# GpSimd's column additions behind the maxima, ScalarE's far sums behind the first two pairs of copies

### Which function is being tuned?

```python
S = S + jnp.eye(n)
Rf = S / jnp.clip(S.sum(axis=1, keepdims=True), 1e-12)
Rb = S / jnp.clip(S.sum(axis=0), 1e-12)[:, None]
Xf, Xb, Xa = (X, X, X)
for s in range(STEPS):
    logits = Xa @ W1 @ W2 @ (Xa @ W3).T
    idx = jnp.argsort(-logits, axis=1)
    csum = jnp.cumsum(jax.nn.softmax(sorted logits, axis=1), axis=1)
    keep the first sum(csum < 0.9) + 1 of each row
    A = softmax(logits kept, else -inf)
    Xf, Xb, Xa = Rf @ Xf, Rb @ Xb, A @ Xa
    Z = Z + (Xf @ U1[s] + Xb @ U2[s] + Xa @ U3[s])
...
```

### What does the change do?

In the first step GpSimd adds both halves of a row block in the window behind the maxima, and the halves are those of the next row block; so far the second half of a block was added in the window of the next logits. The last two additions of the guess become one instruction with two scalars; this holds for both steps. In the second step ScalarE's four far sums stand two behind the first pair of copies and two behind the second, where they stood one, two and one behind three pairs.

```diff
@@ guess
                 pool.tensor_tensor(spread[:, 0:3], spread[:, 0:3], spread[:, 3:6], ALU.add)
                 pool.drain()
-                pool.tensor_tensor(spread[:, 0:1], spread[:, 0:1], spread[:, 1:2], ALU.add)
-                pool.drain()
-                pool.tensor_tensor(into, spread[:, 0:1], spread[:, 2:3], ALU.add)
+                pool.tensor_scalar(into, spread[:, 0:1], spread[:, 1:2], spread[:, 2:3], ALU.add, ALU.add)
                 last = pool.drain()
@@ first_step(f, odd)
                 guess(0, f, odd)
-                add_columns(f, 1, 2 * f + 2)
                 add_columns(f + 1, 0, 2 * f + 3)
+                add_columns(f + 1, 1, 2 * f + 3)
@@ GpSimd's program
             add_columns(0, 0, 1)
+            add_columns(0, 1, 1)
             with loop(pool, 0, HALF - 1) as j:
                 first_step(2 * j, 0)
                 first_step(2 * j + 1, 1)
             first_step(T - 2, 0)
             guess(0, T - 1, 1)
-            add_columns(T - 1, 1, 2 * T)
@@ ScalarE, between(k) in frame
                         if s == 1 and new:
                             if k == 0:
                                 exponentials(s, f + 1, nxt)
-                            for n in ((0,), (1, 2), (3,), ())[k]:
+                            for n in ((0, 1), (2, 3), (), ())[k]:
                                 last = sum_above(s, nxt, n)
                                 if n == K - 1:
                                     last.then_inc(sums_ready, 1)
```

### What does the profiler show before the change?

How to read it: one execution, slowest core, us unless ns; L and a number is a source line. 1 busy time by engine, 2 the same in 40 slices (tenths; PEclk the granted TensorE clock), 3 DMA queues, 4 the chain that set the end, 5 groups by cost and what they waited for, 6 DMA issues and landing times.

```text
span 3255.7 us, 60969 instructions
## 1 busy us (share of the span) xinstructions
PE 2681.9 (82%) x19762; PEld 1950.4 (60%) x19762; DVE 2430.1 (75%) x5883; ACT 1871.7 (57%) x1852; POOL 560.1 (17%) x1211
## 2 busy tenths in 40 slices
PE   0648878888888529899888898988599998999899
PEld 0336656666666215555555555555388887888788
DVE  4478888888887477888878878887867776777565
ACT  1467777777875367777777777775232222333333
POOL 0043332333331022222112222221000000000000
PEclk9979999999999759999999999999899999999999
DMA  4022323223232102222222222222523333555565
GB/s 153 32 85 100 119 99 109 103 93 118 99 118 80 42 7 70 70 73 77 70 74 77 67 72 66 76 78 76 179 86 125 116 120 116 168 164 166 176 215 164
DMA packets 205110, 333.58 MB, mean 102 GB/s; under 512 B 93664, under 2 KB 151776, under 8 KB 205024
## 3 DMA queue, kind: packets, MB, share of 16 engines
q1 hardware_dynamic: 205024, 332.51, 31.9%
HBM read 240.84 MB, written 60.95 MB: 93 GB/s over the span
## 4 chain that ended last, share of the span: by engine, by line
issue 36%; PE 30%; DVE 16%; POOLq 7%; DVEq 4%; ACT 3%; POOL 1%; ACTq 1%; DMA 1%; SPq 1%
PE acc L1577 4%; PE acc L1579 4%; PE acc L1578 4%; PE acc_z L1577 3%; PE acc_z L1579 3%; PE acc_z L1578 3%; DVE pb L1031 3%; DVE cand L1037 2%; DVE late L1031 1%; DVE a_l L821 1%; POOLq L532 1%; DVEq L1123 1%; PE acc_p L1582 1%; PE acc_p L1583 1%; PE acc L1582 1%
## 5 line engine op out<-in xcount | busy, mean ns | idle before, releaser
L1577 PE MATMUL acc<-m0h,a_h 128*128 128x257 f16 (+1 forms) x1352 | 378.2, 280 | 34.3 <-issue 28.3
L1529 PE MATMUL acc_p<-m0h,pt 128*128 128x257 f16 x1352 | 379.9, 281 | 0.5 <-ACTq L664 0.5
L1579 PE MATMUL acc<-m0h,a_l 128*128 128x257 f16 (+1 forms) x1352 | 377.8, 279 | 0.0
L1531 PE MATMUL acc_p<-m0h,pt 128*128 128x257 f16 x1352 | 376.7, 279 | 0.0
L1578 PE MATMUL acc<-m0l,a_h 128*128 128x256 f16 x1352 | 376.0, 278 | 0.0
L1530 PE MATMUL acc_p<-m0l,pt 128*128 128x256 f16 x1352 | 375.2, 278 | 0.0
L1577 PE MATMUL acc<-wide,a_h 128*128 128x512 f16 (+1 forms) x1014 | 354.6, 350 | 8.2 <-DVE wide L1373 8.2
L1578 PE MATMUL acc<-wide,a_h 128*128 128x512 f16 (+1 forms) x1014 | 353.8, 349 | 0.0
L1579 PE MATMUL acc<-wide,a_l 128*128 128x512 f16 (+1 forms) x1014 | 353.2, 348 | 0.0
L654 ACT ACTIVATE pt<-acc 128x512 f16<-128x512 f32 (+1 forms) x416 | 225.8, 543 | 171.2 <-PE acc L1506 94.0
L698 ACT ACTIVATE dump<-e,minus_one 128x3327 f16<-128x3327 f32 x104 | 318.9, 3066 | 3.0
(11 more groups left out here) (333 smaller groups left out, 7005.7 us busy)
## 6 DMA issues: line engine op xcount, KB each, us to landing
a<-adj_t SPq DMA_DIRECT2D x104, 832.0 KB, 4.7
pt<-adj_t SPq DMA_DIRECT2D x52, 832.0 KB, 4.5
da_h<-a_h SPq DMA_DIRECT2D x52, 416.0 KB, 2.4
da_l<-a_l SPq DMA_DIRECT2D x52, 416.0 KB, 3.3
a_h<-da_h SPq DMA_DIRECT2D x52, 416.0 KB, 3.3
a_l<-da_l SPq DMA_DIRECT2D x52, 416.0 KB, 3.9
a<-adj_n SPq DMA_DIRECT2D x26, 832.0 KB, 4.6
pt<-adj_n SPq DMA_DIRECT2D x26, 832.0 KB, 4.6
```

Source lines behind the costliest of these rows:

```text
L1529: mm(acc_p[:, 0:D + 1], ph, m0h[:, kt, 0:D + 1], start=kt == 0, stop=False)
L1531: last = mm(acc_p[:, 0:D + 1], pl, m0h[:, kt, 0:D + 1], start=False, stop=kt == T - 1)
L1577: mm(acc[:, 0:width], wh, mh, start=(pass_no > 1 and kt == 0), stop=False)
L1579: last = mm(acc[:, 0:width], wl, mh, start=False, stop=final)
```

### How long did it take before?

| | |
|---|---|
| time, median of 3 runs | 3252.26 us (3248.95 to 3257.82) |
| profiled execution: its time, its span | 3258.55 us, 3255.7 us |
| TensorE busy | 2681.9 us (82%) |
| VectorE busy | 2430.1 us (75%) |
| ScalarE busy | 1871.7 us (57%) |
| GpSimd busy | 560.1 us (17%) |
| mean granted TensorE clock | 0.947 of full speed |

### What happened to the run time?

The edit cost 1.1% of the run time.

The changed kernel takes 3286.01 us (median of four runs, 3285.85 to 3287.07) against 3250.61 us before (also four runs, one more than when the table above was made): ratio 1.0108, interval 1.0092 to 1.0124. It is 35.4 us slower. The profiled execution took 3286.16 us, with a span of 3284.4 us.

The account below looks back on a forecast made before the run. VectorE was taken to set the pace in the first step, and its mask's wait for GpSimd's level to be the second step's gain: 3252 + 10 - 48 = 3214 us, range 3182 to 3256.

Parts of the forecast that it names:

- the stall behind the maxima: First step: two additions end to end outlast VectorE's maxima and hold up its next, one-column operation, 2.84 us, every row block.
- stall less mask: First step: that hold-up against 2.4 us given back at VectorE's mask; net loss about 0.4 us times 25, +10 us.
- the wait for the level: Second step: VectorE's mask waits for GpSimd's level, 48.8 us in 17 row blocks, 2.9 us each; this should go.
- what TensorE takes back: Second step: TensorE waits longer for the second pair of copies, eating a third; gain left 2.0 us times 24, -48 us.
- The strongest way to be slower: Both steps, 3275 us: TensorE takes all 3 us of later copies, second step gains nothing, first-step stall stays; slower 0.13.

### Why was the prediction wrong?

The main cause of the measured loss is a longer pause of TensorE in the second step. TensorE waits there for ScalarE's second pair of copies, which bring the transposed weights out of PSUM. ScalarE's far sums, from which GpSimd guesses the level of VectorE's mask, take about 3 us each, and the change put two of them ahead of these copies instead of one. TensorE then stood still for 5.15 us in one piece in every row block, ran the next 4.3 us at half clock (1.2 of 2.4 GHz), and in its fixed order delivered the next logits late. ScalarE's new order alone made the kernel 23.4 us slower, two thirds of the loss, and 44 matmuls that nobody reads, put into the pause of this order, took 35.1 us off again. GpSimd's column additions moved alone made the kernel 12.4 us slower.

**First step, the stall behind the maxima: the mechanism right, the size partly luck.** The forecast was that GpSimd's two column additions, end to end, would outlast VectorE's maxima and hold up the next two-input operation of VectorE, one column wide; it was read from the one row block before the change in which they already ran so (2.84 us). After the change the operation takes 3.15 us instead of 0.14, the mask 3.68 us instead of about 6, and the step is 10.0 us longer; +10 was forecast. With the second addition cut to one block of columns of 13 the operation was back at 0.14 us and the kernel 35.2 us faster than with both additions whole. The Trainium skill's page "SBUF — State Buffer" (section "SBUF: two separate sides") says that VectorE with two SBUF inputs and GpSimd reading SBUF take one pair of ports in turn, each for a whole instruction; the trace agrees, since the one-column operation ends with the addition and the maxima, with one input, keep their 4.34 us. The agreement of the sizes is luck in part. The forecast's two terms, stall less mask, came to 0.4 us per row block; measured they are 72.5 less 55.5 us, 0.7 us in each of 25 row blocks. VectorE's waits for other engines fell at the same time from 8.7 to 1.1 us, a term that the forecast did not have, and brought the sum back to 10.

**Second step, the wait for the level: right.** The forecast was that VectorE's 48.8 us of waiting for GpSimd's level (17 row blocks) would go, because the fourth far sum no longer stands behind the third pair of copies. It went. With the fourth sum early and the second pair of copies not put off, the kernel took 3211.16 us, 41.5 us less than before: this mechanism has about the size that was forecast for the whole second step (-48 us), though less than the full wait, which at 2.9 us in 24 row blocks makes 70 us.

**Second step, what TensorE takes back: the step that failed.** The prediction said that TensorE would wait longer for the second pair of copies and would eat "a third" of the gain, about 1 us per row block. The pause grew by the whole of the added sum, from 1.92 to 5.15 us in the row blocks looked at, and TensorE took all of the gain and 18.5 us more: VectorE, which had waited 2.9 us per row block for the level, now waited 3.5 us for the logits. The runs give the size of the term. Two orders with the fourth sum equally early, which differ only in whether one sum stands ahead of the second pair of copies or behind it, took 3276.13 and 3211.16 us: 65.0 us, some 2.6 us per row block where about 1 was allowed. Two things were left out of it. The first is the granted clock: over the second step it was 0.98 of full speed before and 0.93 after, each pause of 5.15 us being followed by 4.3 us at 0.50. Filling the pause with 44 matmuls that nobody reads held the clock at 1.00 and gave back 35.1 us, to 3241.03. The second is the order: even with the clock held, the kernel is 30 us slower than the one that does not put off the second pair (3241.03 against 3211.16), a difference in which the filling's own cost is included. TensorE's waiting as a sum had hardly been a warning: its waits for copies, and for VectorE to take the last logits, made 75.3 us before (50.0 + 14.2 + 11.1) and 87.6 us after, in the same stretch of 750 us. What changed is that they were many short pauses and became one long one in each row block.

**The strongest way to be slower: named, and wrongly shared out.** It was priced at 3275 us: TensorE takes the whole 3 us of later copies into its order, the second step gains nothing, and the stall in the first step grows to a full microsecond per row block. Nearly all of its 23 us thus stood in the first step. TensorE's half came, but the second step lost 18.5 us where the price had nothing, since the half clock was not in it, and the first step lost only 10.0. The time lies above it and above the range.

**The two halves of ScalarE's change pull against each other.** With only the second pair put off and the fourth sum not early, the kernel took 3332.39 us (+79.7); with only the fourth sum early, 3211.16 us (-41.5). ScalarE's new order does both, and came out at +23.4 us.

**Still open:** how much of the 30 us that remain with the clock held is the filling's own cost; why some short pauses were followed by half clock and others of the same length were not (one of each is named in the last section); and what the merged last addition of the guess does alone, which was not run.

### What carries over to other kernels?

When work is moved within an engine's queue, ask of everything it now stands ahead of how long the consumer will stand still in one piece, and price a long pause of TensorE with the slower clock that followed it here, not with the pause alone. Moving a producer earlier is worth its full gain only if nothing that another engine needs sooner is pushed behind it: here one far sum ahead of the second pair of copies and three behind it gave -41.5 us, two ahead and two behind gave +23.4. When an operation of one engine waits for another engine's whole instruction, as VectorE's did for GpSimd's addition here, a window is wide enough only if the whole of the work ends in it. The first row block of a trace, where the engines are still out of step, can show the collision that a change will make regular, as it did here (2.84 us there, 3.15 us in each row block after).

### What did the runs show of the hardware?

- TensorE's granted clock after a pause: in the changed kernel it was 0.50 to 0.51 over the 4.3 us behind each of four pauses of 5.15 us, the matmuls of 512 columns starting every 0.43 us instead of 0.21. Behind a pause of 1.92 us it was 1.00 over the next 3.6 us in one row block of the kernel before, and 0.63 over the next 4.4 us in one row block of the kernel with only the fourth sum early; so a short pause is not always free. The Trainium skill's page "TensorE: Matmul & The Clock Gate" (Part 1) names two levels, 1.2 and 2.4 GHz; the trace agrees, with 0.50 and 1.00 of full speed.
- Idle work can pay: 44 matmuls in the pause, 4.97 us of them, made the same kernel 35.1 us faster (3276.13 to 3241.03 us), in 26 row blocks.
- An operation on one column of 128 values took 3.15 us instead of 0.14 while GpSimd added 128x1664 values (3.70 us); thirteen maxima of 256 columns took 4.34 us beside two such additions as beside one.
